# The end of the first attention taken per sequence, within the attention loop and the next stage's first block, and a shorter inverse root

## The chip, the cores and the metric

The kernel runs on the 8 cores of one Trainium2 chip. Every core computes two of the sixteen sequences of the batch and shares nothing with the others. The time is that of the slowest core in microseconds (us) on the device. The kernel before took 699.99 us (median of three runs, 699.06 to 765.71). PE is the matrix engine, DVE the vector engine, ACT the scalar engine, POOL the GpSimd engine, and SP issues the DMAs. All arithmetic is in float32.

## The reference

Input x has 16 sequences of 256 tokens and 128 features. Four stages follow one another, each added to its own input after a layer norm:

```python
x = x + _L0_attn_ref(_layernorm(x), ...)   # 16 heads of 8, keys and values from a latent of 32
x = x + _L0_ffn_ref(_layernorm(x), ...)    # 6 layers: windowed attention (16 heads of 64, window 32), then gated MLP
x = x + _L1_attn_ref(_layernorm(x), ...)   # state-space mixer
x = x + _L1_ffn_ref(_layernorm(x), ...)    # 2 layers: windowed attention (8 heads of 64), gated MLP
```

What matters here is the seam between the first two: out @ Wo + bo, the residual, the layer norm, and the token shift that opens the six-layer stage (features 64 to 127 of a token come from the token before). In that stage q and k are divided by their norms before the rotary tables are applied and the scores taken:

```python
def l2norm(t):
    return t / jnp.maximum(jnp.linalg.norm(t, axis=-1, keepdims=True), 1e-12)
```

## The kernel before

A core holds its two sequences as four tiles of 128 tokens, tiles 0 and 1 of sequence 0, tiles 2 and 3 of sequence 1. Activations lie transposed (features on the partitions) in xT, x_all and xi_all, 512 columns wide. PSUM is eight banks of 512 columns: proj0, proj1, turn0, turn1, sc0, sc1, ops and acc. Each engine runs a list of instructions in a fixed order, and semaphores tie the lists together.

**First attention.** A loop over m = 0 to 7 takes half of a tile's heads at a time (tile m // 2, half m % 2). In a pass PE writes four banks of scores (sc0, sc1, proj0, proj1), DVE takes four maxima (line 1009), ACT eight exponentials (line 790), PE transposes the four results (line 1387), DVE copies two of them back (line 1017) and ACT the other two, and PE multiplies with the values of the pass before, `a_values(m - 1)`, into ops for even tiles and acc for odd tiles. After both halves of a tile DVE divides by the sums (`a_norm`, lines 1023 and 1024). Tile 1's quotient is taken in pass 4, so sequence 0 is finished there, and acc is not written again until pass 7.

**The seam.** After the loop and `a_values(7)`, PE multiplies all four tiles with Wo into proj0, DVE adds bias and residual (line 1038), PE transposes xT, DVE takes the layer norm's statistics (`layer_norm`), POOL the root of the variance by a power (lines 633 and 634), DVE normalises, PE transposes back, DVE copies to xi_all (line 1044), and DVE and ACT fill the two halves of hT, the shifted input. While it waits, PE runs products with the identity that nobody reads (`keep_busy`, `wait_normed`). POOL's next step after the root is the table product of line 645, and SP waits for that before it loads the second layer's weights.

**The six-layer stage.** It is 12 blocks (6 layers x 2 sequences, each of two tiles). A string of words per engine (ORDER) gives each engine's order; a word is a step, its tile in the block, and its number, and a stroke marks the block before. In a tile, PE projects six pieces of 512 columns (Q0 to Q5: four of q and k, two of v) through proj0 and proj1 in turn. Of a q or k piece, ACT takes the squares (line 818), DVE sums them and multiplies with the rotary tables (`rotate`: lines 1070, 1076 and 1077) into one of four buffers, POOL adds the two products (line 666, word a). When all four sums are there, POOL takes the inverse root (word i: line 673 and `rsqrt`, lines 650 to 657) and multiplies it in (line 679, word m), and PE transposes the result (line 1485, word R). `rotate` of a tile's first piece needs the buffer that R of the tile before has freed.

`rsqrt` starts from an integer guess and applies the same cubic step twice, six operations each; each operation waits for the one before it. It is called once per tile: 24 times in this stage and 8 times, on half the width, in the last one.

## Time and profile before

| | us |
|---|---|
| median of 3 runs | 699.99 |
| lowest, highest | 699.06, 765.71 |
| the profiled execution | 699.12 |
| its span on the slowest core (core 6) | 696.8 |
| PE busy in that span | 652.4 (94%) |
| DVE busy | 493.8 (71%) |
| ACT busy | 391.9 (56%) |
| POOL busy | 420.2 (60%) |

The span runs from the first to the last instruction of the slowest core; the spans of the eight cores lie between 693.6 and 696.8 us. PE's busy time has the filler products in it. The loop of the first attention ends at about 65 us, the first projection of the six-layer stage starts at 74.92 us, and the last two stages follow without a common stop.

### The profile page before, as it was taken

The numbers are of one execution on the slowest core, as the hardware profiler recorded it, in microseconds if no ns is written. First come the engines' busy times: TensorE is split into PE (matmuls) and PEld (weight loads), VectorE is DVE, ScalarE is ACT, GpSimd is POOL, SyncE is SP. The second block draws the span as 40 slices with busy tenths as digits, with TensorE's granted clock in tenths as the row PEclk, the third lists the DMA queues.
The fourth block names the chain that finished last, engine by engine and source line by source line (L and its number), as shares of the span: only waits on it lengthen the run. The fifth ranks groups of instructions, "written<-read, shape, count | busy, mean of one in ns | idle before, by whom it ended". The sixth has DMA issues, their size and how long they took to land.

```text
span 696.8 us, 25038 instructions; the slowest of 8 cores (693.6 to 696.8 us)
## 1 busy us (share of the span) xinstructions
PE 652.4 (94%) x10352; PEld 466.2 (67%) x10352; DVE 493.8 (71%) x1059; ACT 391.9 (56%) x704; POOL 420.2 (60%) x758
## 2 busy tenths in 40 slices
PE   7998979999999999999999999999999899998896
PEld 6776646766766676666666666667668566666575
DVE  3776667877878787878787868787753758676652
ACT  2774265646656565756565647575742545565652
POOL 6100596867687868786787767776821374845620
PEclk9999999999999999999999999999999999999999
DMA  7400511132323232433223322232230100000000
GB/s 169 138 4 2 159 42 47 41 57 71 87 78 92 81 87 80 81 91 86 78 57 103 99 66 63 77 100 76 58 91 1 46 1 2 1 1 2 1 1 16
DMA packets 35234, 42.35 MB, mean 61 GB/s; under 512 B 6409, under 2 KB 19762, under 8 KB 35122
## 3 DMA queue, kind: packets, MB, share of 16 engines
q1 hardware_dynamic: 34690, 40.69, 21.9%
q8 instruction: 83, 1.36, 0.9%
q14 instruction: 29, 0.24, 0.1%
q10 hardware_dynamic: 432, 0.07, 0.1%
HBM read 22.90 MB, written 0.26 MB: 33 GB/s over the span
## 4 chain that ended last, share of the span: by engine, by line
PE 71%; DVE 14%; issue 5%; POOL 4%; ACT 3%; DMA 0%; POOLq 0%; DVEq 0%; ACTq 0%
PE proj L1319 20%; PE acc L1319 13%; PE sc L1319 12%; PE ops L1319 7%; PE turn L1319 7%; PE turn L1485 5%; PE turn L1538 3%; DVE ssq L1070 2%; DVE rcs L1076 2%; DVE rcs L1077 2%; PE turn L1592 2%; DVE a_nmax L1009 2%; PE turn L1387 1%; DVE ln_st L1134 1%; POOL rcs L679 1%
## 5 line engine op out<-in xcount | busy, mean ns | idle before, releaser
L666 POOL TENSOR_TENSOR rcs<-rcs 128x512 f32<-128x512 f32 x112 | 142.4, 1277 | 69.9 <-DVE rcs L1077 69.2
L1319 PE MATMUL proj<-wqkv,hT 128*128 128x512 f32 x336 | 175.7, 612 | 8.7 <-DVE rcs L1077 6.8
L818 ACT ACTIVATE region<-proj 128x512 f32<-128x512 f32 x112 | 66.8, 596 | 105.4 <-PE proj L1319 105.1
L679 POOL TENSOR_TENSOR rcs<-rcs,inv 128x512 f32<-128x512 f32 x112 | 115.3, 1047 | 2.5
L1070 DVE TENSOR_REDUCE ssq<-region 128x8 f32<-128x512 f32 x112 | 75.7, 676 | 40.8 <-PE turn L1485 26.9
L1076 DVE TENSOR_TENSOR rcs<-proj,rots 128x512 f32<-128x512 f32 x112 | 76.2, 681 | 0.0
L1077 DVE TENSOR_TENSOR rcs<-proj,rots 128x512 f32<-128x512 f32 x112 | 76.2, 680 | 0.0
L1485 PE MATMUL turn<-ident,rcs 128*128 128x128 f32 x448 | 66.3, 278 | 7.2 <-ACT oT L765 3.4
L1319 PEld LDWEIGHTS proj<-wqkv,hT 128*128 128x128 f32 x336 | 53.7, 191 | 25.2 <-issue 10.7
L1485 PEld LDWEIGHTS turn<-ident,rcs 128*128 128x128 f32 x448 | 50.5, 143 | 28.0 <-issue 13.6
L1319 PE MATMUL sc<-kT,region 64*32 64x64 f32 (+2 forms) x3392 | 59.5, 225 | 3.4 <-issue 3.4
L1319 PEld LDWEIGHTS sc<-kT,region 64*32 64x32 f32 (+1 forms) x3392 | 51.8, 108 | 15.4 <-issue 14.2
L765 ACT ACTIVATE pbuf<-turn 128x512 f32<-128x512 f32 x68 | 40.6, 597 | 32.0 <-PE turn L1538 24.6
L1319 PEld LDWEIGHTS acc<-oT,wo 128*128 128x128 f32 x448 | 53.3, 192 | 7.8 <-issue 5.3
L1319 PE MATMUL acc<-oT,wo 128*128 128x128 f32 x448 | 55.9, 277 | 0.7 <-ACT oT L765 0.7
L1319 PEld LDWEIGHTS ops<-v_win,pbuf 64*32 64x32 f32 (+1 forms) x1216 | 37.1, 107 | 27.0 <-ACT pbuf L765 20.8
L1319 PE MATMUL turn<-xnT,w 128*128 128x256 f32 (+1 forms) x192 | 50.4, 401 | 2.3 <-DVE region L1152 1.5
L765 ACT ACTIVATE oT<-turn 128x512 f32<-128x512 f32 x68 | 38.0, 596 | 20.4 <-PE turn L1592 18.7
L1319 PE MATMUL ops<-v_tile,pbuf 64*32 64x65 f32 (+1 forms) x576 | 47.7, 226 | 0.6 <-ACT pbuf L765 0.6
L1319 PE MATMUL ops<-v_win,pbuf 64*32 64x65 f32 (+1 forms) x1216 | 46.4, 224 | 1.0 <-DVE o_tok L1121 1.0
L851 ACT ACTIVATE pbuf<-pbuf 128x512 f32<-128x512 f32 x64 | 40.2, 628 | 9.3 <-DVE pbuf L1090 5.0
L1319 PEld LDWEIGHTS turn<-xnT,w 128*128 128x128 f32 (+1 forms) x192 | 32.7, 183 | 11.7 <-issue 4.7
(300 smaller groups left out, 1360.7 us busy)
## 6 DMA issues: line engine op xcount, KB each, us to landing
v_win<-v_tile SPq DMA_DIRECT2D x96, 130.0 KB, 2.4
wqkv<-in_L0f_wqkv SPq DMA_DIRECT2D x36, 256.0 KB, 3.5
v_win<-v_tile SPq DMA_DIRECT2D x72, 65.0 KB, 2.1
wo<-in_L0f_wo SPq DMA_DIRECT2D x24, 128.0 KB, 4.3
w<-in_L0f_w SPq DMA_DIRECT2D x6, 341.0 KB
wqkv<-in_L1f_wqkv SPq DMA_DIRECT2D x6, 256.0 KB, 4.1
rows<-in_lb_rows SPq DMA_DIRECT2D x6, 128.0 KB, 5.7
w<-in_L0f_w SPq DMA_DIRECT2D x6, 128.0 KB
```

What stands on the lines that cost most here:

```text
L666: pool.tensor_tensor(rc[k % 4], rc[k % 4], rs[k % 4], ALU.add).then_inc(c.summed, 1)
L679: pool.tensor_tensor(v, v, f, ALU.mult).then_inc(c.roped, 1)
L765: return act.activation(out_, in_, ACT.Copy)
L818: act.activation(sq[k % 2], proj[(u * c.J + j) % 2][:], ACT.Square).then_inc(c.sq_ready, 1)
L851: act.activation(p, p, ACT.Exp).then_inc(c.p_ready, 1)
L1009: dve.tensor_reduce(a_nmax[n % A_BANKS][:], a_sc[n % A_BANKS][:].rearrange("p (h k) -> p h k", h=2), AX_X, ALU.max, negate=True).then_inc( ...
L1070: dve.tensor_reduce(ssq[:, u % 2, 8 * j:8 * j + 8], sq[k % 2].rearrange("p (h d) -> p h d", d=HD), AX_X, ALU.add).then_inc(c.sum_ready, 1)
L1076: dve.tensor_tensor(rc[k % 4].rearrange("p (h r d) -> p h r d", r=2, d=HD // 2), q, tab[0], ALU.mult)
L1077: dve.tensor_tensor(rs[k % 4].rearrange("p (h r d) -> p h r d", r=2, d=HD // 2), q[:, :, ::-1, :], tab[1], ALU.mult).then_inc(c.rotated, 1)
L1319: return pe.matmul(o, l, r, start=start, stop=stop, skip_group_check=True)
L1485: last = pe.transpose(turn[j % 2][:, i * P:(i + 1) * P], rc[(u * QK + j) % 4][:, i * P:(i + 1) * P], ident[:])
L1538: last = pe.transpose(turn[i][:, j * P:(j + 1) * P], bprob[i][:, j * P:(j + 1) * P], ident[:])
```

## The change

Three things are changed.

1. Sequence 0's seam is done in the attention loop: Wo in pass 5 (`end_out(0)`), its residual and transposes in pass 5, statistics, root and normalising in pass 6, the input of the next stage at the head of pass 7. All of it uses the bank acc, and PE waits for `x_ready` before `a_values(6)` writes that bank. Every piece has 256 columns, two tiles, where it had 512 columns, four tiles.
2. Sequence 1's seam is done among the steps of the first block of the six-layer stage: on PE behind Q0.1, Q0.3 and Q0.5 of tile 0, on DVE behind the four rotations of tile 0, on ACT behind the second v copy, on POOL (`layer_norm_factor(3)`) ahead of the first sum. The first block's masks come behind the statistics. The filler products of the seam are gone; those of the first tile stay.
3. The second step of `rsqrt` is the quadratic one, four operations in place of six.

DVE's order in pass 6 of the loop (L1009 and L1019 are the maxima, L1017 and L1027 the copies), before and now:

```order
L1009 TENSOR_REDUCE a_nmax<-sc 128x2 [waits s_a_p,s_a_s_full] x2
L1009 TENSOR_REDUCE a_nmax<-proj 128x2 [waits s_a_p,s_a_s_full] x2
L1017 COPY oT<-turn 128x512 [waits s_a_o_full,s_a_pt] x2
L1023 RECIPROCAL rcs<-ops 128x128 [waits s_a_o_full]
L1024 TENSOR_TENSOR oT<-ops,rcs 128x128 [waits s_dve_step]
```

```order
L1019 TENSOR_REDUCE a_nmax<-sc 128x2 [waits s_a_p,s_a_s_full] x2
L1046 BN_STATS ln_st<-acc 128x6 [waits s_e_turned]
L1046 BN_STATS ln_st<-acc 128x6
L1049 BN_AGGR ln_mv<-ln_st 128x2 [waits s_dve_step]
L1049 BN_AGGR ln_mv<-ln_st 128x2
L1019 TENSOR_REDUCE a_nmax<-proj 128x2 [waits s_a_p,s_a_s_full] x2
L1027 COPY oT<-turn 128x512 [waits s_a_o_full,s_a_pt] x2
L1056 TENSOR_SCALAR ln_h<-acc,ln_mv,rstd 128x128 [waits s_rstd_ready]
L1056 TENSOR_SCALAR ln_h<-acc,ln_mv,rstd 128x128
L1033 RECIPROCAL rcs<-ops 128x128 [waits s_a_o_full]
L1034 TENSOR_TENSOR oT<-ops,rcs 128x128 [waits s_dve_step]
L1062 TENSOR_SCALAR xi_all<-acc 128x256 [waits s_e_back]
```

Four statistics instructions stand between the maxima, two normalising ones ahead of the division, and the copy to xi_all ahead of the maxima of pass 7.

PE's order at the start of the six-layer stage, where the product with a_wo, the transposes of xT and ln_h and the 512-wide projections are named by their operands, before and now:

```order
L1319 MATMUL ops<-ident 128x128 x6
L1319 MATMUL proj<-wqkv,hT 128x512 [waits lb_h_top,lb_w_qkv0,lb_h_bot,s_identb_ready,s_x_ready]
L1319 MATMUL proj<-wqkv,hT 128x512
L1319 MATMUL ops<-ident 128x128 x4
L1319 MATMUL proj<-wqkv,hT 128x512 [waits lb_rotated]
L1319 MATMUL ops<-ident 128x128 x4
```

```order
L1368 MATMUL proj<-wqkv,hT 128x512 [waits lb_h_top,lb_w_qkv0,lb_h_bot,s_identb_ready,s_a_o]
L1368 MATMUL proj<-wqkv,hT 128x512
L1368 MATMUL acc<-oT,a_wo 128x256 [waits s_a_o]
L1368 MATMUL ops<-ident 128x128 x4
L1368 MATMUL proj<-wqkv,hT 128x512 [waits lb_rotated]
L1368 MATMUL ops<-ident 128x128 x4
L1368 MATMUL proj<-wqkv,hT 128x512 [waits lb_rotated]
L1372 MATMUL acc<-ident,xT 128x128 [waits s_xT_ready]
L1372 MATMUL acc<-ident,xT 128x128
L1368 MATMUL ops<-ident 128x128 x4
L1368 MATMUL proj<-wqkv,hT 128x512 [waits lb_rotated]
L1368 MATMUL ops<-ident 128x128 x4
```

Q0.0 and Q0.1 (the first two projections) now stand directly behind the attention; Wo for sequence 1 comes after them, the transposes of its xT after Q0.3, and those of ln_h after Q0.5, two rows further on.

The diff, with context cut:

```diff
--- before.py
+++ after.py
@@ -114,6 +114,11 @@
+FIRST = {"pe": (("Q", 0, 0, 1), ("Q", 0, 0, 3), ("Q", 0, 0, 5)), "act": ("v", 0, 0, 1),
+         "dve": (("r", 0, 0, 0), ("r", 0, 0, 1), ("r", 0, 0, 2), ("r", 0, 0, 3))}
...
@@ -628,15 +633,11 @@
-            def inverse_root(src, scale):
-                link(pool.tensor_scalar(rstd[:], src, scale, 1e-5, ALU.mult, ALU.add))
-                pool.tensor_tensor(rstd[:], rstd[:], minus_half[:], ALU.pow).then_inc(s.rstd_ready, 1)
-            def layer_norm_factor(k):
+            def layer_norm_factor(k, tiles):
                 pool.wait_ge(s.ln_stats, k)
-                inverse_root(ln_mv[:, :, 1], 1.0)
+                link(pool.tensor_scalar(rstd[:, tiles], ln_mv[:, tiles, 1], 1.0, 1e-5, ALU.mult, ALU.add))
+                pool.tensor_tensor(rstd[:, tiles], rstd[:, tiles], minus_half[:, tiles], ALU.pow).then_inc(s.rstd_ready, 1)
...
@@ -648,13 +649,17 @@
                 link(pool.tensor_scalar(y.bitcast(I32), src.bitcast(I32), -0.5, RSQRT_SEED, ALU.mult, ALU.add))
-                for _ in range(2):
-                    link(pool.tensor_tensor(t, y, y, ALU.mult))
-                    link(pool.tensor_tensor(t, t, src, ALU.mult))
-                    link(pool.tensor_scalar(p, t, 0.375, -1.25, ALU.mult, ALU.add))
-                    link(pool.tensor_tensor(p, p, t, ALU.mult))
-                    link(pool.tensor_scalar(p, p, 1.875, None, ALU.add))
-                    link(pool.tensor_tensor(y, y, p, ALU.mult))
+                link(pool.tensor_tensor(t, y, y, ALU.mult))
+                link(pool.tensor_tensor(t, t, src, ALU.mult))
+                link(pool.tensor_scalar(p, t, 0.375, -1.25, ALU.mult, ALU.add))
+                link(pool.tensor_tensor(p, p, t, ALU.mult))
+                link(pool.tensor_scalar(p, p, 1.875, None, ALU.add))
+                link(pool.tensor_tensor(y, y, p, ALU.mult))
+                link(pool.tensor_tensor(t, y, y, ALU.mult))
+                link(pool.tensor_tensor(t, t, src, ALU.mult))
+                link(pool.tensor_scalar(t, t, -0.5, 1.5, ALU.mult, ALU.add))
+                link(pool.tensor_tensor(y, y, t, ALU.mult))
...
@@ -730,7 +735,7 @@
-            layer_norm_factor(1)
+            layer_norm_factor(1, slice(0, T))
             pool.memset(m_xn[:, :, 0:XP], 0.0).then_inc(s.zeroed, 1)
...
@@ -741,9 +746,9 @@
             pool.sem_inc(s.m_w, 1)
-            layer_norm_factor(2)
+            layer_norm_factor(2, slice(0, TS))
             first_tables(lb, s.lb_c)
+            layer_norm_factor(3, slice(TS, T))
             for n in range(lb.N):
...
@@ -803,6 +808,11 @@
+            def shifted(b):
+                act.wait_ge(s.x_ready, b + 1)
+                copy(hT[64:P, b, PAD + 1:PAD + S], seq(xi_all, b)[64:P, 0:S - 1]).then_inc(lb.h_bot, 1)
...
@@ -947,17 +957,17 @@
+            shifted(0)
             act.wait_ge(s.m_in, 96)
...
             lb_step, ld_step = layers(lb), layers(ld)
-            act.wait_ge(s.x_ready, 1)
-            for n in range(B):
-                copy(hT[64:P, n, PAD + 1:PAD + S], seq(xi_all, n)[64:P, 0:S - 1]).then_inc(lb.h_bot, 1)
             for n in range(lb.N):
...
                     lb_step(*word)
+                    if word == FIRST["act"]:
+                        shifted(1)
             for stage, kind, b, t, i in moves(TURN["act"]):
...
@@ -1023,26 +1033,58 @@
+            def end_sum(b):
+                dve.wait_ge(s.a_acc, b + 1)
+                link(dve.scalar_tensor_tensor(seq(xT, b), acc[:, 0:S], a_b[:, 2:3], seq(xT, b), ALU.add, ALU.add))
+                dve.sem_inc(s.xT_ready, 1)
+                dve.tensor_scalar(seq(x_all, b), seq(xT, b), 1.0, None, ALU.mult)
+            def end_stats(b):
+                dve.wait_ge(s.e_turned, 2 + b)
+                for t in range(TS):
+                    last = dve.bn_stats(ln_st[:, TS * b + t, :], acc[:, S + t * P:S + (t + 1) * P])
+                link(last)
+                for t in range(TS):
+                    last = dve.bn_aggr(ln_mv[:, TS * b + t, :], ln_st[:, TS * b + t, :])
+                last.then_inc(s.ln_stats, 1)
+            def end_normed(b):
+                dve.wait_ge(s.rstd_ready, 2 + b)
+                for t in range(TS):
+                    k = TS * b + t
+                    last = dve.tensor_scalar(ln_h[:, k, :], acc[:, S + t * P:S + (t + 1) * P], ln_mv[:, k, 0:1], rstd[:, k:k + 1],
+                                             ALU.subtract, ALU.mult)
+                last.then_inc(s.e_ready, 1)
+            def end_input(b):
+                dve.wait_ge(s.e_back, 2 + b)
+                link(dve.tensor_scalar(seq(xi_all, b), acc[:, 0:S], 1.0, None, ALU.mult))
+                dve.sem_inc(s.x_ready, 1)
+            def end_top(b):
+                dve.tensor_scalar(hT[0:64, b, PAD:PAD + S], seq(xi_all, b)[0:64, :], 1.0, None, ALU.mult).then_inc(lb.h_top, 1)
             for m in range(2 * T):
+                if m == 7:
+                    end_input(0)
                 for r in range(4):
                     a_max(4 * m + r)
+                    if m == 6 and r == 1:
+                        end_stats(0)
                 for r in range(2):
...
                     dve.tensor_copy(identb[:], ident[:]).then_inc(s.identb_ready, 1)
+                if m == 5:
+                    end_sum(0)
+                if m == 6:
+                    end_normed(0)
+                if m == 7:
+                    end_top(0)
                 if m >= 2 and m % 2 == 0:
...
-            dve.wait_ge(s.a_acc, 1)
-            link(dve.scalar_tensor_tensor(xT[:], proj[0][:], a_b[:, 2:3], xT[:], ALU.add, ALU.add))
-            dve.sem_inc(s.xT_ready, 1)
-            dve.tensor_scalar(x_all[:], xT[:], 1.0, None, ALU.mult)
-            dve.wait_ge(s.e_turned, 2)
-            layer_norm(turn[0][:], 2).then_inc(s.e_ready, 1)
-            dve.wait_ge(s.e_back, 2)
-            link(dve.tensor_scalar(xi_all[:], turn[1][:], 1.0, None, ALU.mult))
-            dve.sem_inc(s.x_ready, 1)
...
@@ -1296,13 +1338,20 @@
-            for n in range(B):
-                dve.tensor_scalar(hT[0:64, n, PAD:PAD + S], seq(xi_all, n)[0:64, :], 1.0, None, ALU.mult).then_inc(lb.h_top, 1)
-            masks(lb, s.lb_c)
             lb_step, ld_step = layers(lb), layers(ld)
...
                     lb_step(*word)
+                    if word == FIRST["dve"][0]:
+                        end_sum(1)
+                    if word == FIRST["dve"][1]:
+                        end_stats(1)
+                        masks(lb, s.lb_c)
+                    if word == FIRST["dve"][2]:
+                        end_normed(1)
+                    if word == FIRST["dve"][3]:
+                        end_input(1)
+                        end_top(1)
             for stage, kind, b, t, i in moves(TURN["dve"]):
...
@@ -1328,15 +1377,6 @@
-            def wait_normed(stats, root, normed):
-                keep_busy(4, proj[1])
-                pe.wait_ge(s.ln_stats, stats)
-                keep_busy(6, proj[1])
-                pe.wait_ge(s.rstd_ready, root)
-                keep_busy(4, proj[1])
-                pe.wait_ge(s.e_ready, normed)
...
@@ -1407,8 +1447,26 @@
+            def end_out(b):
+                pe.wait_ge(s.a_o, TS * (b + 1))
+                mm(acc[:, 0:S], a_wo[:], oT[:, 0, b * S:(b + 1) * S]).then_inc(s.a_acc, 1)
+            def end_turn(b):
+                pe.wait_ge(s.xT_ready, b + 1)
+                turn_tiles(acc[:, S:2 * S], lambda t: seq(xT, b)[:, t * P:(t + 1) * P], TS).then_inc(s.e_turned, 1)
+            def end_back(b):
+                pe.wait_ge(s.e_ready, 2 + b)
+                turn_tiles(acc, lambda t: ln_h[:, TS * b + t, :], TS).then_inc(s.e_back, 1)
...
                 a_scores(m)
+                if m == 5:
+                    pe.wait_ge(s.c_in, 64)
+                    end_out(0)
+                if m == 7:
+                    pe.wait_ge(s.x_ready, 1)
                 if m >= 1:
...
@@ -1417,19 +1475,12 @@
                     a_turn(m, r)
+                if m == 5:
+                    end_turn(0)
+                if m == 6:
+                    end_back(0)
             a_values(2 * T - 1)
-            pe.wait_ge(s.c_in, 64)
             pe.wait_ge(s.a_o, T - 1)
-            mm(proj[0][:, 0:(T - 1) * P], a_wo[:], oT[:, 0, 0:(T - 1) * P])
-            pe.wait_ge(s.a_o, T)
-            mm(proj[0][:, (T - 1) * P:T * P], a_wo[:], oT[:, 0, (T - 1) * P:T * P]).then_inc(s.a_acc, 1)
-            keep_busy(3, proj[1])
-            pe.wait_ge(s.xT_ready, 1)
-            turn_tiles(turn[0], lambda t: xT[:, t * P:(t + 1) * P]).then_inc(s.e_turned, 1)
-            wait_normed(2, 2, 2)
-            turn_tiles(turn[1], lambda t: ln_h[:, t, :]).then_inc(s.e_back, 1)
-            keep_busy(6, ops)
-            pe.wait_ge(s.x_ready, 1)
...
@@ -1441,7 +1492,7 @@
-            held = {}
+            held = {acc.name: (None, ((s.x_ready, B),))}
...
@@ -1792,6 +1843,12 @@
                     lb_step(*word)
+                    if word == FIRST["pe"][0]:
+                        end_out(1)
+                    if word == FIRST["pe"][1]:
+                        end_turn(1)
+                    if word == FIRST["pe"][2]:
+                        end_back(1)
             for stage, kind, b, t, i in moves(TURN["pe"]):
...
```

## Rows read from the trace of the kernel before

**Rows 1.** Page, engines: busy us (share of the span) and instructions.

```profile
PE 652.4 (94%) x10352; PEld 466.2 (67%) x10352; DVE 493.8 (71%) x1059; ACT 391.9 (56%) x704; POOL 420.2 (60%) x758
```

**Rows 2.** Chain of waits, 40 to 130 us: start us, us, what.

```profile
52.95 1.88 DVE a_nmax L1009 x3
54.82 0.66 DVE oT L1017
55.62 1.23 PE turn L1387 x8
...
83.84 0.31 POOL ssq L673
...
88.53 2.04 POOL rcs L679 x2
...
97.60 0.30 POOL ssq L673
...
103.36 0.66 PE turn L1485 x4
```

**Rows 3.** Timeline of DVE: start us, us, instruction [idle before, releaser].

```profile
52.34 1.29 DVE L1009 TENSOR_REDUCE a_nmax<-sc 128x2 f32<-128x512 f32 x2 [1.92 <-PE proj L1319]
...
57.99 1.29 DVE L1009 TENSOR_REDUCE a_nmax<-sc 128x2 f32<-128x512 f32 x2 [0.73 <-PE proj L1319]
...
67.07 0.75 DVE L1038 SCALAR_TENSOR_TENSOR xT<-proj,a_b,xT 128x512 f32<-128x512 f32 x1 [0.58 <-PE proj L1319]
...
68.63 0.89 DVE L975 BATCH_NORM_STATS2 ln_st<-turn 128x6 f32<-128x128 f32 x4 [0.23 <-PE turn L1323]
...
74.75 0.88 DVE L1053 CAST mask<-maskf 128x512 bf16<-128x512 f32 x2
76.79 0.69 DVE L1070 TENSOR_REDUCE ssq<-region 128x8 f32<-128x512 f32 x1 [1.17 <-ACT region L818]
...
78.59 0.67 DVE L1070 TENSOR_REDUCE ssq<-region 128x8 f32<-128x512 f32 x1
...
90.40 0.69 DVE L1070 TENSOR_REDUCE ssq<-region 128x8 f32<-128x512 f32 x1 [6.21 <-PE turn L1485]
...
125.60 0.50 DVE L1134 BATCH_NORM_STATS2 ln_st<-acc 128x6 f32<-128x128 f32 x2 [1.23 <-PE acc L1319]
126.13 0.25 DVE L1137 BATCH_NORM_AGGREGATE ff_mv<-ln_st 128x2 f32<-128x6 f32 x2
...
128.06 0.72 DVE L1144 TENSOR_SCALAR ln_h<-acc,ff_mv,ff_rstd 128x128 f32<-128x128 f32 x2
```

**Rows 4.** Timeline of PE, same columns.

```profile
65.07 0.91 PE L1319 MATMUL proj<-oT,a_wo 128*128 128x384 f32 x2
...
67.93 0.65 PE L1323 MATMUL turn<-ident,xT 128*128 128x128 f32 x4 [0.23 <-DVEq L1039]
...
74.92 1.96 PE L1319 MATMUL proj<-wqkv,hT 128*128 128x512 f32 x4
```

**Rows 5.** Timeline of POOL, same columns.

```profile
87.49 0.25 POOL L655 TENSOR_TENSOR inv_p<-inv_p,inv_t 128x32 f32<-128x32 f32 x1
...
88.20 0.25 POOL L657 TENSOR_TENSOR inv<-inv,inv_p 128x32 f32<-128x32 f32 x1
...
93.76 3.75 POOL L666 TENSOR_TENSOR rcs<-rcs 128x512 f32<-128x512 f32 x3
...
126.77 0.73 POOL L684 TENSOR_TENSOR ff_rstd<-ff_rstd,minus_half 128x2 f32<-128x2 f32 x1
```

**Rows 6.** PE's waits from 104 us on: total us, times, longest us.

```profile
PE turn L1485 <- POOL rcs L679: 0.8, 2, 0.4
```

**Rows 7.** Stretches: length, busy us of each engine (x), PE's clock, DMA share, GB/s.

```profile
86.00:89.00 3.00, 2.02 (x17) 1.75 (x15) 0.00 (x0) 1.08 (x2) 2.34 (x9) 1.00 0.30 85
...
546.00:548.00 2.00, 0.88 (x4) 0.40 (x4) 1.94 (x9) 0.66 (x2) 0.24 (x2) 1.00 0.04 14
...
550.00:552.00 2.00, 2.00 (x6) 0.97 (x5) 1.38 (x3) 0.76 (x2) 0.00 (x0) 0.50 0.55 163
```

## The prediction

> **What bounds the kernel.** I read four views in this order: the page, the chain of waits, the timelines of the engines around the seam, and the waits of PE. PE is busy 94% of the span, POOL 60% [rows 1]; over most of the program PE is the limit, and work taken from another engine is worth only what PE waits for it. Around the seam this is not so. In the attention loop the chain runs three maxima and a copy on DVE, then the transposes on PE, then the next scores [rows 2]: DVE and PE hand a pass to each other every 5.65 us, which is the distance between the two first maxima [rows 3]. DVE has a gap once a pass, 1.92 us before pass 6 and 0.73 us before pass 7, the passes behind an odd and an even one (the even one has the division) [rows 3]. Between the end of the attention and the first projection lie 9.85 us, 65.07 to 74.92 [rows 4], a plain relay in which no real work overlaps. And in the first block the chain is POOL's alone: it takes the root of tile 0 from 83.84, multiplies from 88.53, takes the root of tile 1 from 97.60 and lets go of the chain only at 103.36, where PE takes over with a transpose [rows 2]. DVE stands idle for 6.21 us in that time, waiting for a transpose that waits for POOL [rows 3].
>
> All times are in the profiled execution, 699.12 us; its span is 696.8, and 2.3 us lie around it, which nothing here touches. The median of the three runs shown is 0.87 us above it; I set every result against 699.6, midway between the two.
>
> **Term 1, the seam taken out: -9.85.** The first projection stands where Wo stood, directly behind the last values, and needs only sequence 0's input. So it starts 9.85 us earlier, less what the loop grows by.
>
> **Term 2, the loop grows: +2.1.** By passes, with 256 columns where rows show 512.
> - Pass 5. Wo stands on PE ahead of the values and hence of the transposes on which DVE's copy waits. Before, the copy starts at 54.82, the moment the last three maxima end (52.95 and 1.88 [rows 2]), and the transpose that it waits for is done just then by the chain, so I give PE no room there: +0.43 (four products of 512 columns start within 1.96 less a tail of 0.25 us, 0.86 per projection [rows 4]; half of that). The residual fits DVE's gap of 1.92 us: about 0.4 (half of 0.75) and a signal. The two transposes stand ahead of the scores: +0.25, somewhat more than a third of 0.65 [rows 4].
> - Pass 6. The statistics stand between the maxima, at full price: 0.50 and 0.25, +0.75 [rows 3]. The power runs on POOL, idle here, under the maxima and copies. The transposes back stand ahead of the scores: +0.25.
> - DVE gets 0.72 for normalising [rows 3] and about 0.4 with 0.1 of signal for the input, 1.2 in all, of which 0.73 falls into its gap and some into the 0.25 by which the scores are late. So the maxima of pass 7 start some 0.2 later again, and PE's values wait for `x_ready`, on the same DVE instruction, another 0.2: +0.4.
> Sum 0.43 + 0.25 + 0.75 + 0.25 + 0.4 = 2.1. The ends: 1.4 if the PE pieces fit the gaps and only DVE's work above them counts; 3.2 if every hand-over costs its signal, 0.26 us each (the statistics start 0.70 after the four transposes, of which 0.44 is the transposes themselves [rows 3, 4]), four times. I take 2.1, since the chain in [rows 2] names the instructions that are pushed. The first projection then starts at 67.2.
>
> **Term 3, the first block grows: +4.56.** From the first projection to POOL's first multiplication are 13.61 us before (74.92 to 88.53 [rows 2, 4]). Now:
> - Rotation 0 starts 1.87 us behind the projection and takes 1.80 [rows 3, 4]: 69.05 to 70.85. The residual and the copy to x_all follow, 0.8 (0.4, a signal of 0.15, 0.25): rotation 1 to 73.45.
> - DVE's statistics wait for the transposes of xT, which stand on PE behind Q0.3, and Q0.3 waits for rotation 1 to leave its bank. That is a stall that did not exist: 0.13 for the signal to PE and 0.86 for Q0.3, 0.25 for two transposes, 0.26 for the signal, DVE idle from 73.45 to 74.95. Then 0.75 for the statistics, 0.88 for the masks [rows 3] with a signal, and rotation 2 starts at 76.65, not at 71.65 or so.
> - POOL's power for sequence 1 stands ahead of its first sum. With 0.73 for the power [rows 5] and 0.3 before it, it ends at 76.85. Then three sums, 3.75 [rows 5], to 80.6. Rotation 2 is done at 78.45, and normalising (0.72) and rotation 3's sum at 79.8, so POOL is the later one. Its root, 4.69 us before (83.84 to 88.53 [rows 2]), starts at 80.65 and would end at 85.34.
> So the first multiplication would come at 85.34 instead of 88.53: 3.19 us of the 7.75 (terms 1 and 2) are left; 4.56 went into the block. Two things that sit there cost nothing: `end_input(1)` waits for PE behind Q0.5, but DVE has 6.21 us of idle [rows 3] behind it, and ACT's shift waits for the same signal with nothing urgent behind it. If that cover went, the second tile's rotations would move by its 0.6 us.
>
> The ends: 3.1 if the statistics need not wait (1.5 less), 5.6 if four more signals of 0.26 stand in the row.
>
> **Term 4, the shorter root.** Two operations of twelve go, a product and an addition, 0.71 us from 87.49 to 88.20 [rows 5]. In tile 0 and tile 1 POOL holds the chain (83.84 to 103.36 [rows 2]): -0.71 each, -1.42. The other 30 calls lie where PE waits for POOL's multiplication 0.8 us in all, twice [rows 6]: between 0 and -0.8, I take 0, as PE's own work fills the time.
>
> **Sum.** -9.85 + 2.1 + 4.56 - 1.42 = -4.6. On the profiled execution that is 694.5, on the median of the runs 695.4; I say **695.0**. The second layer's weights load earlier, because the table product no longer waits for the seam; nobody waits for them either way, and their transfers leave the time in which the first windows are built: 0. With all terms at their low ends (1.4, 3.1, 0.8 more from the roots) it is -7.6, with all at their high ends (3.2, 5.6) -2.5.
>
> **Rival A, PE's clock falls in the stall (20%).** Behind the transposes of xT (to 74.7) and four filler products of 128 columns (0.86, as one projection of 512 [rows 4]) PE has nothing to do from 75.6 to 78.5. Before, the clock stayed at 1.00, 2.4 GHz, over 3 us with 2.02 busy, but fell to 0.50, 1.2 GHz, at 550 to 552, after a stretch with 0.88 busy of 2 [rows 7]. The new gap is nearer to the second. At half the clock, Q0.4, Q0.5, the transposes and the fillers take twice as long, and the first transpose behind POOL comes up to 1.8 us late, of which POOL's own queue (a sum and two products ahead of its need) hides most: 0.3 to 1.8 us, about 1, so 696.0. It decides only if the fall lasts into that transpose. The Trainium skill, "TensorE: Matmul & The Clock Gate", Part 1, says that the engine's default is the slow clock and that activity releases it; by that rule the removed fillers and the new gap would bring this rival about, and the rows of this case agree that a gap is followed by the lower clock.
>
> **Rival B, slower: two relays in place of one (6%).** If no piece overlaps, each sequence pays its relay in full: 0.43 + 0.26, 0.4 + 0.15, 0.25 + 0.26, 0.75, 1.3 for the power, 0.72, 0.5, 0.5 and some signals, about 6.0 (each piece as priced above). Twice 6.0 less 9.85 less two roots of 0.71 is +0.7: 700.3. The point at which it turns the sign is 5.6 per sequence. For it speaks that rotation 1 and the statistics already wait in a row; against it DVE's gaps and its idle 6.21 us [rows 3].
>
> **Rival C, the block hides all of sequence 1 (6%).** Then terms 1 and 2 stay whole, with both roots: -9.85 + 2.1 - 1.42 = -9.2, so 690.4. It needs POOL not to be pushed by the power and the stall not to reach rotation 2; the chain, POOL without a gap from 83.84 on [rows 2], speaks against it.
>
> **Rival D, the shorter root pays wherever it stands (1%).** 30 further times 0.71 is 21.3 us: 673.7. [rows 6] leaves 0.8 of it.
>
> **How the numbers follow.** The forecast, between -2.5 and -7.6, has 67%, A 20%, B 6%, C 6%, D 1%. The range 691.5 to 698.3 is -8.1 to -1.3: it takes in the forecast with both its ends and most of A (whose worst is 1.8 on top of the high end), and leaves out B, C, D and the rest of A, together not quite 2 in 10. A measurement of this kernel tells a change from none at about 2%, 14 us: faster than 686 needs D or something unseen, 2%; slower than 714 has no mechanism here, 1%; within 2% 97%.
>
> **What the profile will show.** Right: first projection (512 wide, into proj) at about 67.2, passes 5 to 7 of the loop together 2.1 us longer; a DVE gap of about 1.5 us ahead of the first block's statistics (term 3); POOL's first multiplication at about 84.6 and its second root 0.71 shorter; every later landmark some 4.6 us earlier, and PE's idle behind it unchanged. Wrong: a loop longer by more than 3, POOL waiting between its sums for DVE, a lower clock between 76 and 90, or a lead at 105 us that has shrunk at the end of the program, which would say that later stages gave it back.

## The result and the profile after

The changed kernel takes 695.73 us (median of 22 runs; the kernel before, timed beside it, 698.80). The ratio is 0.9953, with an interval of 0.9941 to 0.9965: 3.3 us faster, where -4.6 was forecast. Inside the 2% that a measurement of this kernel can tell, the two are the same.

The page of the changed kernel, engines; under it two of its DMA queues, with packets, MB and share:

```profile
PE 646.6 (93%) x10306; PEld 461.4 (67%) x10306; DVE 494.4 (71%) x1062; ACT 392.6 (57%) x704; POOL 404.2 (58%) x696
...
q8 instruction: 82, 1.34, 0.8%
q14 instruction: 28, 0.23, 0.1%
```

Beside [rows 1] POOL has 16 us less work and PE 46 fewer matmul records: 23 filler products of two records each. That they are gone matters later.

The first attention and the seam on core 5, timeline of DVE, then of PE and POOL (start us, us, instruction, idle before and its releaser):

```profile
53.15 1.29 DVE L1019 TENSOR_REDUCE a_nmax<-sc 128x2 f32<-128x512 f32 x2 [1.30 <-PE proj L1368]
54.36 0.49 DVE L1046 BATCH_NORM_STATS2 ln_st<-acc 128x6 f32<-128x128 f32 x2
...
59.87 1.29 DVE L1019 TENSOR_REDUCE a_nmax<-sc 128x2 f32<-128x512 f32 x2 [0.21 <-PE proj L1368]
...
75.52 0.50 DVE L1046 BATCH_NORM_STATS2 ln_st<-acc 128x6 f32<-128x128 f32 x2 [1.44 <-PE acc L1372]
...
87.35 0.69 DVE L1112 TENSOR_REDUCE ssq<-region 128x8 f32<-128x512 f32 x1 [3.62 <-PE turn L1536]
```

```profile
67.63 1.98 PE L1368 MATMUL proj<-wqkv,hT 128*128 128x512 f32 x4
69.45 0.59 PE L1368 MATMUL acc<-oT,a_wo 128*128 128x256 f32 x2
...
79.04 1.12 PE L1368 MATMUL proj<-wqkv,hT 128*128 128x512 f32 x2 [2.67 <-DVE rcs L1119]
```

```profile
76.74 0.88 POOL L640 TENSOR_TENSOR rstd<-rstd,minus_half 128x2 f32<-128x2 f32 x1
77.60 3.71 POOL L671 TENSOR_TENSOR rcs<-rcs 128x512 f32<-128x512 f32 x3
...
85.49 2.04 POOL L684 TENSOR_TENSOR rcs<-rcs,inv 128x512 f32<-128x512 f32 x2
```

DVE's two gaps in the loop have shrunk from 1.92 and 0.73 [rows 3] to 1.30 and 0.21 us, since DVE has more work in each stretch; the seam of 9.85 us [rows 4] has left the path between the attention and the projections. The price stands in block 0 (the first block): 1.44 us of DVE's idle ahead of the statistics, 2.67 us of PE's ahead of Q0.4, a power ahead of POOL's sums, and 3.62 us where DVE stood idle for 6.21.

One execution of each, medians over the eight cores, us. "Loop" is from the first maximum of the first attention to the first 512-wide projection, "seam in block 0" from there to POOL's first multiplication, "block 0" from ACT's table load behind it to the block's layer-norm root, blocks 1 to 5 and 6 to 11 from there to the corresponding root and on to the state-space stage's. Names are those of the experiments below.

| kernel | loop | seam in block 0 | block 0 | blocks 1-5 | blocks 6-11 |
|---|---|---|---|---|---|
| before | 56.65 | 13.61 | 30.43 | 179.85 | 234.40 |
| changed | 48.89 | 17.86 | 29.73 | 179.78 | 233.10 |
| root_only | 56.65 | 12.91 | 29.74 | 179.01 | 233.71 |
| seam_only | 49.15 | 18.52 | 30.44 | 180.46 | 234.23 |
| reorder | 48.74 | 15.50 | 29.74 | 179.94 | 233.19 |
| loop | 47.51 | 17.86 | 29.72 | 179.69 | 233.28 |
| pad23 | 48.87 | 17.80 | 29.70 | 178.80 | 233.54 |
| seam_pad23 | 48.91 | 18.51 | 30.44 | 179.13 | 233.91 |

The changed kernel leads by 3.5 us when the seam is over, by 4.2 behind block 0, by more than 5 at the state-space stage. The time is that of the slowest core, and there the lead is smaller. Medians over the runs, span of the fastest, the median and the slowest of the eight cores:

| kernel | fastest | median | slowest |
|---|---|---|---|
| before | 692.6 | 694.8 | 696.6 |
| changed | 687.3 | 689.3 | 693.0 |
| seam_only | 690.8 | 692.8 | 697.0 |
| seam_pad23 | 689.1 | 691.3 | 693.5 |
| pad23 | 686.7 | 688.4 | 692.5 |
| reorder | 685.0 | 687.4 | 692.8 |
| loop | 686.0 | 688.2 | 692.9 |
| both | 683.5 | 685.0 | 689.0 |

A typical core gained 5.5 us, the slowest 3.6. Why the cores have drifted apart was the question of most experiments. They ran on several chips; the slowest core of the kernel before, timed beside each, took 696.6 to 697.0 us. A ratio below is of this kernel to the kernel before timed beside it, and can differ by some tenths of a per cent from the ratio of the medians; a gain in us is worked out from the ratio unless two times are given.

### The profile page after: what moved, and what is told of

It reads as the page before. It is cut to its first block, busy times and chain, and to the rows that moved or that the text cites. A ratio compares the mean times of both kernels' runs of the same rounds, so it can differ in the third digit from the quotient of the medians.

```text
span 693.5 us, 24891 instructions; the slowest of 8 cores (687.5 to 693.5 us)
## 1 busy us (share of the span) xinstructions
PE 646.6 (93%) x10306; PEld 461.4 (67%) x10306; DVE 494.4 (71%) x1062; ACT 392.6 (57%) x704; POOL 404.2 (58%) x696
## 3 DMA queue, kind: packets, MB, share of 16 engines
q8 instruction: 82, 1.34, 0.8%
## 4 chain that ended last, share of the span: by engine, by line
PE 76%; DVE 13%; issue 5%; ACT 3%; POOL 2%; DMA 0%; POOLq 0%; DVEq 0%; ACTq 0%
PE proj L1368 22%; PE acc L1368 13%; PE sc L1368 13%; PE ops L1368 7%; PE turn L1368 7%; PE turn L1536 5%; PE turn L1589 3%; PE turn L1643 2%; DVE ssq L1112 2%; DVE rcs L1118 2%; DVE rcs L1119 2%; DVE a_nmax L1019 2%; PE turn L1427 1%; DVE ln_st L1176 1%; ACT oT L770 1%
```

## The experiments

### The two halves of the change: root_only, seam_only

```diff
 # root_only: the kernel before, with item 3 of the change alone
 # seam_only: the changed kernel, with the old second step of the root
```

> The kernel before with the shorter root alone. Theory T1 (the root pays only where POOL holds the chain): in the first block each of the two roots is 0.71 us shorter, so from the first projection to POOL's first multiplication 12.9 us instead of 13.61, and from there to the root of block 0's layer norm another 0.7 less; later one more 0.7 where the last block of the six-layer stage meets the state-space stage; in sum -2.1 to -2.8 us, ratio 0.996 to 0.997. Rival T2 (PE's own work hides everything behind the first block): -1.4 us, ratio 0.998. Rival T3 (every root pays): -20 us, ratio 0.97.

Measured: 696.84 us, ratio 0.9970 (0.9960 to 0.9981), as T1 said of the sum. But the root pays in other places too: blocks 1 to 5 are 0.84 us shorter in the table, where T1 had nothing.

> The changed kernel with the old, longer root. Under T1 it gives the rest: from the first maximum of the attention to the first projection 48.9 us (before 56.65), from there to POOL's first multiplication 18.6 us (before 13.61), so a lead of 3.1 us, and nothing more later; the ratio about 0.9955 to 0.997. Under T2 the lead of the seam would be the larger part of the measured 3.1 us, with the same 3.1 us here. If the seam's lead is given back later (a rival for the gap between the forecast of 4.6 and the measured 3.1 us), the interval between block 0's and block 10's roots is longer than before by 1 us or more.

Measured: 699.56 us, ratio 1.0008 (0.9998 to 1.0018). A miss: the landmarks show a lead of 2.6 us when the seam is over (7.5 from the loop, 4.9 given back), and nothing of it is left in the time. The halves do not add up: 2.1 us faster with the root alone and 0.6 slower with the seam alone make 1.5, and the changed kernel has 3.3.

### Two attempts at the price: reorder, loop

```diff
 # reorder: transposes of xT behind Q0.2 (was Q0.3), of ln_h behind Q0.4 (was Q0.5)
-FIRST = {"pe": (("Q", 0, 0, 1), ("Q", 0, 0, 3), ("Q", 0, 0, 5)),
+FIRST = {"pe": (("Q", 0, 0, 1), ("Q", 0, 0, 2), ("Q", 0, 0, 4)), "pool": ("a", 0, 0, 1),
 # power on POOL behind the sum a0.1, masks behind rotation 3
-            layer_norm_factor(3, slice(TS, T))
+                    if word == FIRST["pool"]:
+                        layer_norm_factor(3, slice(TS, T))
```

> The changed kernel, with the transposes of sequence 1's xT behind Q0.2 instead of Q0.3, those of ln_h behind Q0.4 instead of Q0.5, the power of sequence 1 behind POOL's second sum instead of ahead of the first, and the masks behind the fourth rotation. Theory S (the block grows because DVE's statistics wait for PE behind Q0.3 and POOL's power for the statistics): DVE's gap of 1.44 us ahead of the statistics goes, POOL sums the first two pieces early, and from the first projection to POOL's first multiplication it is 14.3 us, not 17.86: 3.5 us less, ratio to before about 0.990. Rival W (the block grows by the work added to DVE, 3.3 us of residual, statistics, masks, normalising and input): the work is still there, so at most the 1.4 us of the gap come back, 16.4 us.

Measured: 15.50 us from the first projection to POOL's first multiplication, 2.36 less than in the changed kernel, between the two theories. The time is 695.59 us, ratio 0.9948 (0.9928 to 0.9967): the gain is not in it.

```diff
 # loop: statistics ahead of pass 6's maxima; Wo between the transposes of pass 5
+                if m == 6:
+                    end_stats(0)
                 for r in range(4):
                     a_max(4 * m + r)
-                    if m == 6 and r == 1:
-                        end_stats(0)
```

> The changed kernel, with the statistics of sequence 0 ahead of the four maxima of pass 6 (where DVE had a gap of 1.30 us) instead of between them, and its product with Wo between the second and third transpose group of pass 5 instead of ahead of the values. Theory L (the pieces cost their own length because they stand on the chain): the statistics fit the gap, -0.75, and the product falls into PE's gap of 0.44, -0.4: from the first maximum to the first projection 47.6 us, not 48.74. Rival H (the loop's growth is hand-over time, not place): 48.7, no change.

Measured: loop 47.51 us, 1.38 less than the changed kernel's median, as theory L said; 695.85 us, ratio 0.9952 (0.9937 to 0.9967). Again a local gain that the time does not show. Three kernels with different leads at 105 us end at the same time. Their median cores do not: against the changed kernel reorder's is 1.9 us and loop's 1.1 us earlier, while their slowest cores are where the changed kernel's is (692.8 and 692.9 against 693.0).

### What the traces showed

PE's rows that wait for nothing that the profile shows. The first is of the kernel before, the second of the changed one, the third of seam_only, all on core 5; the fourth of `both` (below), core 7:

```profile
327.76 0.44 PE L1319 MATMUL sc<-kT,region 64*32 64x64 f32 x26 [1.19 <-issue]
```

```profile
360.75 0.55 PE L1368 MATMUL sc<-kT,region 64*32 64x64 f32 x31 [1.66 <-issue]
```

```profile
362.74 0.73 PE L1365 MATMUL sc<-kT,region 64*32 64x64 f32 x33 [3.28 <-issue]
```

```profile
357.45 0.48 PE L1369 MATMUL sc<-kT,region 64*32 64x64 f32 x33 [3.32 <-issue]
```

Such gaps stand inside a run of scores. In the kernel before they are in blocks 1, 6 and 8 on all cores (148, 327 and 400 us on core 0), in the changed one in 2, 4, 7 and 9 (178, 250, 357 and 430; the second is only 0.35 us long on core 6), and in the same blocks in the kernels above that were made from it.
| kernel, block | run begins at | records before the gap | instruction | = |
|---|---|---|---|---|
| before, 1 | 4201 | 44 | 4289 | 16 x 256 + 193 |
| before, 6 | 11126 | 38 | 11202 | 43 x 256 + 194 |
| before, 8 | 13896 | 61 | 14018 | 54 x 256 + 194 |
| changed, 2 | 5495 | 37 | 5569 | 21 x 256 + 193 |
| changed, 4 | 8265 | 60 | 8385 | 32 x 256 + 193 |
| changed, 7 | 12420 | 31 | 12482 | 48 x 256 + 194 |
| changed, 9 | 15190 | 54 | 15298 | 59 x 256 + 194 |

(A record is a weight load and a matmul.) This holds far beyond the table. In the fourteen traces PE stops 449 times for 0.5 us or more without a releaser between 60 and 535 us; 433 of these stops stand at 256k + 193 or 194, and the other 16 all in front of one product near 500 us in seam_only and before41. And each of the 433 ends 1.06 to 1.64 us after a q8 packet has landed, so the next piece of instructions is what PE waits for.

Not every such number has a gap. With 29 instructions or fewer of the run ahead of it there was none, but neither was there one in the changed kernel where 86 instructions (45 x 256 + 193) or 102 (53 x 256 + 193) of another run of scores stand ahead. The number says where a gap can be; what else it takes is open. And a gap need not be in a run of scores: the changed kernel has one more in block 5, at 38 x 256 + 194, among the products with the values. It is 1.77 us long on core 7, 0.41 on core 3, and absent on the others. Core 7:

```profile
293.91 0.24 PE L1368 MATMUL sc<-v_tile,pbuf 64*32 64x65 f32 x1 [1.77 <-issue]
```

The seam's 23 fillers are 92 instructions; without them the numbers fall elsewhere in every later block. The gap in block 7 is 0.8 to 1.7 us long in the changed kernel and up to 3.3 in its relatives. Its length follows the q8 packet in front of it, which took 0.9 to 3.1 us; the six gaps of more than 2 us stand behind packets of 2.2 to 3.1 us. The DMA view of 3 us (355 to 358) has that packet alone in q8: packets, MB, and its time as a share of 16 engines over the 3 us. First `loop`, core 0, with a gap of 3.31 us (5.8% are 2.8 us), then the changed kernel, core 0, with one of 0.82 (1.9% are 0.9 us):

```profile
q8 instruction: 1, 0.02, 5.8%
```

```profile
q8 instruction: 1, 0.02, 1.9%
```

Behind five of the six gaps of more than 2 us the clock fell. Behind the sixth, of 2.68 us on core 3 of seam_only, it stayed at full, as behind one of 1.74 us in block 4 of the changed kernel, core 3:

```profile
363.47 0.48 PE L1365 MATMUL sc<-kT,region 64*32 64x64 f32 x33 [2.68 <-issue]
```

The changed kernel, core 5, stretches of 1 us (length, busy of PE, PEld, DVE, ACT, POOL, PE's clock, DMA share, GB/s):

```profile
358.00:359.00 1.00, 1.00 (x38) 0.76 (x36) 1.00 (x3) 0.69 (x2) 0.74 (x1) 1.00 0.29 90
359.00:360.00 1.00, 0.09 (x14) 0.00 (x0) 0.97 (x2) 0.40 (x1) 0.54 (x1) 1.00 0.39 92
360.00:361.00 1.00, 0.25 (x31) 0.25 (x33) 0.00 (x0) 0.00 (x0) 0.95 (x1) 0.98 0.70 191
361.00:362.00 1.00, 1.00 (x31) 0.59 (x9) 0.62 (x1) 0.00 (x0) 0.32 (x1) 0.50 0.78 195
```

PE has no work at full clock first; the clock, 2.4 GHz until then, is at 1.2 GHz behind the gap. The distance between the layer-norm roots around it is 38.79 us on this core and 36.4 to 36.9 on the others. Core 7 has such a fall too, from 294.8 to 298.2 us behind the gap in block 5: there the distance is 38.89 us against 35.5 to 36.1. In the five kernels with these positions (changed, seam_only, reorder, loop, both) 6 of 40 cores have such a fall between 354 and 369 us, at a price of 2 to 5 us for gap and fall together; of the 48 cores of the six with the positions of before, none has a fall between 110 and 530 us. With 6 in 40, three executions in four have such a core among eight (an estimate: 1 - 0.85^8 = 0.73). In each of the five profiles it is the slowest core.

### Positions moved by fillers: pad23, pad6, seam_pad23, before41

The position theory of the texts below: the gaps come where a number 256k + 193 falls deep in a block's run of scores, wherever that is in time, so products added or removed earlier in the stream move them.

```diff
 # pad23 (27), pad6 (10): the changed kernel; seam_pad23: seam_only with 27
                     if c is lb and u == 0 and j >= 2:
-                        keep_busy(4, ops)
+                        keep_busy(27 if j == 4 else 4, ops)
```

> The changed kernel with 23 more filler matmuls on TensorE (ident x ident into ops) before it waits for the rotation in front of projection Q0.4 of block 0, where it stands idle 2.67 us anyway. Position theory: TensorE's stream comes in pieces of 256 instructions of 64 bytes, and its long idle gaps without a releaser (0.6 to 3.3 us, at the scores matmuls sc<-kT,region) come where instruction 256k+193 falls late in a block's second run of 128 of these; the seam's removed fillers shifted that by 91 instructions, so the gaps moved from blocks 1, 6 and 8 (before) to 2, 4, 7 and 9 (after), and the one in block 7, at about 360 us, lets the clock fall on one or two cores of an execution. These 23 put the positions back: gaps of 0.6 to 1.4 us in blocks 1, 6, 8 (about 143, 322, 395 us), none in 2, 4, 7, 9, no clock below full between 100 and 530 us, slowest core 1 to 2.5 us earlier than in the changed kernel: 693.2 to 694.7, ratio to before 0.992 to 0.994. Rival (the gaps belong to moments or transfers, not to positions): gaps stay in blocks 2, 4, 7, 9, time as the changed kernel, 0.995.

Measured: gaps in blocks 1, 6, 8 on all eight cores, none in 2, 4, 7, 9, no clock below full from 110 to 530 us. 694.37 us, ratio 0.9915 (0.9882 to 0.9947). The place is settled for the position theory, the gain is not. The theory had the slowest core 1 to 2.5 us earlier; it is 0.5 earlier (692.5 against 693.0), and as far behind the median core as before the repair (4.1 us, 3.7 in the changed kernel). The time, 694.37 us, is in the range that was expected, but the medians give 0.9941 (694.37 to 698.47 beside it), with six runs the interval touches the changed kernel's, and most of what it gains lies outside the spans. So the gaps in blocks 2, 4, 7 and 9 are not all that holds the changed kernel's slowest core back. In pad23 three cores stop in pass 7 of the attention for 0.70 to 1.35 us (below), and two of them are the slowest of that profile. Core 5, block 6:

```profile
323.73 0.44 PE L1368 MATMUL sc<-kT,region 64*32 64x64 f32 x27 [0.94 <-issue]
```

> As the 23, with 6 more fillers at the same place. Position theory: instruction 256k+193 falls 96 and 83 instructions into the second run of blocks 4 and 9 (gap there), 50 and 37 into that of blocks 2 and 7 (between the 29 that gave none and the 61 that did), in no other block's: two gaps, perhaps four, the one of block 7 short or gone; slowest core 1 to 3 us earlier than the changed kernel, 692.7 to 694.7, ratio 0.991 to 0.994. Rival: gaps and time as the changed kernel, 0.995.

Measured: 695.7 us, ratio 0.9947 (0.9928 to 0.9967); a miss. Gaps in blocks 4 and 9 as expected, a full one (0.8 to 1.6 us) in block 2, where 50 instructions stand ahead, and a new one at 453 us in another run of scores, 0.6 to 2.2 us on six cores, with a fall of the clock on core 1. Six cores have one of 0.38 to 0.94 us near 92 us, in block 0, too. The one at 453 us stands at 256k + 194 too (behind 57 records of a run that begins at 15952). Block 7's gap is gone; another took its part. My list of dangerous runs was too short.

```diff
 # before41: the kernel before
+                    if c is lb and u == 0 and j == 2:
+                        for _ in range(20):
+                            mm(ops[0:32, 0:32], ident[0:32, 0:32], ident[0:32, 0:32])
 # and 21 more behind keep_busy(8, ops) ahead of the first turn
```

> The kernel before with 41 more matmuls of 32 x 32 in front of waits of TensorE in block 0 (20 before projection Q0.2, 21 before the first turn of the rotated queries), 164 instructions, which bring 256k+193 to the places of the changed kernel. Position theory: the gaps without a releaser leave blocks 1, 6, 8 and come in 2, 4, 7, 9 (about 184, 256, 363, 436 us), the clock falls at about 363 to 370 us on a core or two; time 0.5 to 3 us longer than before, ratio 1.001 to 1.004. Rival: gaps stay in blocks 1, 6, 8, time within 0.7 us of before, 0.999 to 1.001.

Measured: 701.48 us, ratio 1.0032 (1.0012 to 1.0053). The gaps left 1, 6, 8 and stand in 2, 4, 7, 9 on all cores; the clock fell at 365 us on core 5 and at 258 on core 2. Core 5, block 7:

```profile
364.19 0.46 PE L1319 MATMUL sc<-kT,region 64*32 64x64 f32 x33 [1.64 <-issue]
```

Of the 2.2 us, 0.35 are the 41 products themselves (13.96 in place of 13.61 to POOL's first multiplication), 1.2 lie in blocks 1 to 5, with two gaps there in place of one. The same arithmetic and the same waits are slower because instructions stand elsewhere in the stream.

> The changed kernel with the root of before (the seam's moves alone) and the 23 fillers that bring TensorE's instruction positions back to those of the kernel before. The seam alone without them was 1.0008 of before, 699.56 us, though its landmarks at the end of the seam led by 2.6 us. Position theory: gaps in blocks 1, 6 and 8 as before, none in 2, 4, 7, 9, and the lead of 2 to 2.6 us reaches the end: 696.2 to 697.5, ratio 0.996 to 0.998. Rival (the lead is lost to something else, as on the slowest core to the spread of the first attention alone): 699 to 700, ratio 1.000 to 1.001.

Measured: 695.43 us, ratio 0.9949 (0.9935 to 0.9963), against 1.0008 without the fillers: 4.1 us, more than the theory had. Median core -1.5, slowest -3.5 us; the last 0.6 lies outside the spans and is not explained. So the moves of the seam are worth 3.6 us, and the fillers bring them out. They are not small: four of them took 1.05 us, the 27 take 6.19, so the 23 are 5.1 us of work, not the 2.6 that the expectation of both_pad23 has. Half fills PE's wait ahead of Q0.4, the rest makes Q0.4 2.3 us later (13.72 us behind the first projection in place of 11.41, in both pairs), and POOL's first multiplication does not feel it (18.51 and 18.52 us). Core 0 of pad23:

```profile
72.92 6.19 PE L1368 MATMUL ops<-ident 128*128 128x128 f32 x54
```

That fillers only kept the clock up is no way out: seam_only's falls at 77 to 84 us are gone in seam_pad23, but they had cost its median core nothing, and pad6, with fillers and other positions, stays at 0.9947.

### Together: both, both_pad6, both_pad23

The edits of reorder and loop in one kernel, with 0, 6 and 23 fillers.

> The changed kernel with the later places for the seam's steps in block 0 and with the two edits of the first attention's last passes (each measured alone), and the 6 fillers. If the leads add up (2.4 us and 1.2 us at TensorE's landmarks) and the fillers keep the clock up: last landmark 3.5 us before the changed kernel's, slowest core 688 to 691, time 690.5 to 692.5, ratio 0.988 to 0.991. Rival (what is gained before 100 us is lost to the spread between the cores, as in the two kernels alone): 695.5, 0.995.

> The two sets of edits together and no fillers added. Each alone was at 0.995, as the changed kernel, though TensorE's landmark behind block 0's statistics came 2.4 and 1.2 us earlier. Position theory: gaps in blocks 2, 4, 7, 9, the one of block 7 at about 355 us with a clock fall on one or two cores in an execution: slowest core 689.5 to 692, time 692 to 694.5, ratio 0.990 to 0.994, slower than with 6 or 23 fillers by 1 to 3 us while the fastest core is within 1 us of theirs. Rival (fillers only keep the clock up at the seam, positions do not matter): a clock fall at 70 to 84 us and no more spread later, 690.5 to 691.5.

> The later places for the seam's steps in block 0 and the two edits of the first attention's last passes together, with the 23 fillers instead of the 6. If leads and positions add: TensorE's gaps without a releaser in blocks 1, 6 and 8 alone (with one after 495 us on some cores), last landmark some 3.5 us before that of the changed kernel with 23 fillers; since 23 fillers take 2.6 us and the wait that they stand in is shorter here (about 1.4 us), 0 to 1.2 us of that is given back in block 0. Time 689 to 692, ratio 0.985 to 0.991. Rival (the 23 cost more than the positions bring): 691.5 to 693.5, above the kernel with 6 fillers (691.28, 0.988).

Measured: 691.28 (0.9880, 0.9849 to 0.9911) with 6, 691.56 (0.9889, 0.9871 to 0.9906) with none, 693.05 (0.9908, 0.9892 to 0.9925) with 23. Leads that did nothing alone add up here to 4 us: the median core of `both` is 4.3 us ahead of the changed kernel's and the slowest 4.0. Without fillers it is faster than I had from the position theory (692 to 694.5), although gaps and one fall at 357 us came where it puts them; the rival's number (690.5 to 691.5) is nearer, its mechanism (a fall at 70 to 84 us) was not seen. With 23 the rival was right: the wait in front of Q0.4 is 0.43 us in `both`, the 5.1 us of fillers make that projection 4.5 us later, and from POOL's first multiplication to ACT's table load it takes 10.9 us in place of 7.5. The fastest version is 8.4 us below the kernel before by the ratio, 7.2 by the medians (691.28 and 698.47).

### The second kind of gap: late_pad23

```diff
 # pad23, and layer 1's weights are issued when the first attention is stored
                 sp.wait_ge(c.tables, 1)
+                sp.wait_ge(s.x_ready, 2)
                 load_rows(1)
```

In the changed kernel and its relatives some cores lose up to 1.9 us in the values of pass 7, at instruction 6 x 256 + 193. Core 1 of the changed kernel, core 4 of seam_pad23:

```profile
67.47 0.30 PE L1368 MATMUL acc<-oT,rcs 128*32 128x128 f32 x1 [0.70 <-issue]
```

```profile
68.20 0.30 PE L1365 MATMUL acc<-oT,rcs 128*32 128x128 f32 x1 [1.90 <-issue]
```

> The changed kernel with the 23 fillers, and layer 1's weights transferred only once the last division of the first attention has been stored (as in the kernel before, where they ran from 72.6 us; in the changed kernel at 57 to 75 us). TensorE's waits without a releaser (0.2 to 0.7 us on three to five cores) in the values of pass 7 stand at instruction 1729 = 6 x 256 + 193. If the transfers make that piece of instructions late, the waits go and the first projection comes 48.73 us after the first maximum on all eight cores (48.73 to 50.47 with the 23 alone): slowest core 0.3 to 1 us earlier, 693.4 to 694.2. If the piece is late by its position alone, the waits stay and the time is 694.4. If block 1 then waits for its weights, a gap with DMA as releaser shows at 105 to 125 us.

Measured: the loop takes 48.72 to 48.75 us on all eight cores, so the transfers of layer 1's weights, which the change brought forward to 57 to 75 us, make this piece of instructions late. The q8 packets say the same: here the piece has landed by 61.2 us on every core, in pad23 between 61.3 and 66.2, and at 65.4 or later on the three cores that stop. But the time is 700.57 us, ratio 1.0011 (0.9993 to 1.0030): neither theory had it. Core 5, PE's timeline, and the issues between 74 and 104 us (KB each, median us to landing), under them the same of pad23:

```profile
103.80 0.28 PE L1369 MATMUL ops<-v_win,pbuf 64*32 64x65 f32 x1 [6.31 <-DMA v_win<-v_tile]
```

```profile
wqkv<-in_L0f_wqkv SPq DMA_DIRECT2D x6, 256.0 KB, 7.0
v_win<-v_tile SPq DMA_DIRECT2D x8, 130.0 KB, 5.2
```

```profile
v_win<-v_tile SPq DMA_DIRECT2D x7, 130.0 KB, 2.4
```

The v windows of block 0 stand in SP's queue behind 2 MB of weights; they are issued later and land after 5.2 us, not 2.4. PE waits for them 3.0 to 7.4 us and its clock falls on every core. The early weights, which I had priced at 0, are needed: once the seam no longer holds block 0 back, its windows are on time only if the weights have gone ahead of them, at the price of the stops in pass 7.

## Why the prediction was right and where it was not

- **Terms 1 and 2, -7.75.** Measured 56.65 - 48.89 = -7.76. On four cores it is 7.9, on the others up to 1.1 less by the gaps in pass 7, which no term had.
- **Term 3, block 0 grows.** With the first root 13.61 to 17.46 was forecast, 17.86 came: 0.4 too little. The stall has its size (1.44 us, forecast 1.5) and its place (the statistics 7.9 us behind the first projection, forecast 7.75). The power took 0.88 us where [rows 5] has 0.73, and the shortened root 4.10 in place of 3.98, from 81.39 on core 5. A slip in the working, rotation 2 "not at 71.65 or so" (it is 72.65 by the same steps), enters no sum.
- **Term 4, the roots.** The two calls on the chain gave 0.70 and 0.69 (root_only). The other thirty were taken at 0 with -0.8 as the bound. That was low. In root_only blocks 1 to 5 and 6 to 11 are 0.84 and 0.69 shorter, in the pair seam_pad23 and pad23 0.33 and 0.37. POOL's layer-norm roots on core 1, first of the kernel before, then of root_only:

```profile
198.01 0.22 POOL L683 TENSOR_SCALAR ff_rstd<-ff_mv 128x2 f32<-128x2 f32 x1 [0.87 <-DVE ff_mv L1137]
233.95 0.22 POOL L683 TENSOR_SCALAR ff_rstd<-ff_mv 128x2 f32<-128x2 f32 x1 [1.29 <-DVE ff_mv L1137]
269.40 0.22 POOL L683 TENSOR_SCALAR ff_rstd<-ff_mv 128x2 f32<-128x2 f32 x1 [0.87 <-DVE ff_mv L1137]
```

```profile
196.29 0.22 POOL L686 TENSOR_SCALAR ff_rstd<-ff_mv 128x2 f32<-128x2 f32 x1 [1.59 <-DVE ff_mv L1140]
231.74 0.22 POOL L686 TENSOR_SCALAR ff_rstd<-ff_mv 128x2 f32<-128x2 f32 x1 [1.52 <-DVE ff_mv L1140]
267.18 0.22 POOL L686 TENSOR_SCALAR ff_rstd<-ff_mv 128x2 f32<-128x2 f32 x1 [1.57 <-DVE ff_mv L1140]
```

  The roots follow each other at 35.45 and 35.44 us with the short root, in the kernel before at 35.94 and 35.45; 35.64 is the least that any core has in every second block. PE's waits for POOL do not show it: between 105 and 545 us they go from 1.1 to 0.8 us in all on this core. So the term lies at or beyond the bound from [rows 6] (0.70 us in the pair, 1.53 in root_only), and through which wait it comes is open.
- **The sum.** On a typical core the terms made -4.2 behind block 0 (forecast -4.6) and -5.5 at the end. The step that failed is the one from there to the time: "every later landmark some 4.6 us earlier, and PE's idle behind it unchanged". PE's idle did change, since the fillers that the change removes are part of its instruction stream, and the slowest core gave back 1.9 of the 5.5. I had looked for the price of the removed fillers in the seam alone, as rival A. For seam_only the positions account for it (697.0 and 693.5 us on the slowest core, without and with 23 fillers). For the changed kernel itself they account for 0.5 us at most (693.0 and 692.5), and the rest of the 1.9 is not shown. Two of the signs that the prediction lists as wrong came true, a lower clock between 76 and 90 us (on core 3) and, on the slowest core, a lead that had shrunk at the end. That the time lies so near the forecast is in part luck: the roots gave more than the 0 that was taken, and the slowest core lost somewhat more than that.
- **Rival A.** The clock did fall in the stall, on core 3 of the changed kernel (77 to 81 us) and on five cores of seam_only; POOL's first multiplication came 17.73 and 18.44 to 18.60 us behind the projection there, 17.85 to 17.88 and 18.57 to 18.58 on the rest. The fall is real, and lasting 3.4 us it was free at that place; where it lasted 6.8 us, on core 1 of seam_only and core 6 of loop, the way from that multiplication to the block's layer-norm root was 0.2 and 1.0 us longer. The falls that cost more stand at 258 to 455 us, where PE is the bound. The Trainium skill, "TensorE: Matmul & The Clock Gate", Part 1, has activity as what releases the fast clock; both places agree with it, and what a fall costs only the bound tells.
- **Rivals B, C and D** fall: the block hid part of sequence 1, neither all nor nothing.

What stays open: what makes a packet of 16,384 bytes take 3 us in place of 0.9 in block 7; why a number 256k + 193 deep in some runs of scores has no gap; how much of the changed kernel's own shortfall is the fall at 361 us (2.2 us on core 5 of its profile), how much pass 7 and how much something else, since pad23 moved its slowest core by 0.5 us only; and what lies outside the slowest core's span: 1.8 to 1.9 us in the four kernels with 23 fillers, 2.6 in the changed kernel, 1.9 to 2.3 in the kernel before.

## What to carry to other kernels

A kernel of some 20,000 instructions on one engine has a layout, and filler products belong to it: removing them moved waits of 1 us from three blocks into four others, and the lead of an edit vanished. When an edit shows in the landmarks but not in the time, compare the spans of all cores and the rows whose releaser is "issue", and try the edit at one or two other positions of the stream before judging it. And a transfer that "nobody waits for" has its place in a queue: ask what is behind it before moving it either way.

## What the runs showed of the hardware

- PE's instructions come in pieces of 256 (16.3 KB a packet on q8). In dense runs of short matmuls (64 records in 0.85 us) PE stood still for 0.5 to 3.3 us; 433 of 449 stops of 0.5 us or more without a releaser, in fourteen traces, stand at instruction 256k + 193 or 194, 62 or 63 before a piece ends, and end 1.06 to 1.64 us after a q8 packet has landed. A packet of 16,384 bytes took 0.9 us at its shortest and 3.1 in front of the longest stop in block 7.
- Transfers make a piece late: at 6 x 256 + 193 up to 1.9 us with the weights under way, none on eight cores without them.
- A stop of 1.66 us in PE-bound work at 2.4 GHz was followed by 1.2 GHz, and the block was 2.2 us longer than on cores with an ordinary gap (38.79 against 36.6); a stop of 2.68 us at such a place was not followed by it; the waits of 3 to 7 us in late_pad23 were followed by the same fall on all cores.
- The 128x2 power on POOL took 0.73 us in the loop and 0.88 in block 0.
